# A perceiver kernel: the expert layer's router worked tile by tile, its slots inverted by matrix products, and its rows gathered and scattered per tile; key copies of the first batch on two queues

### What does this kernel compute?

```python
x = x + cross_attention(layernorm(x), ctx)             # 16 heads of 16
...
h = clip(residual + ctx @ Wo, -100, 100)               # end of the causal attention
hn = rmsnorm(h, ln2_w)                                 # 1024 rows of 256
probs = softmax(hn @ Wr)                               # 8 experts
topv, topi = top_k(probs, 2); topv = topv / sum(topv)
o[e] = (silu(hn @ Wg[e]) * (hn @ Wu[e])) @ Wd[e]       # hidden width 512
out = clip(h + sum over the two experts of topv * o, -100, 100)
x = x + out
```

### Which lines change?

In the first batch of the first cross attention, half of the first group's key copies are issued by ScalarE, all of them within the first block. In the expert layer, projection, clip, transposition, norm and logits are done tile by tile in one block together with the router; the norm's factor is applied to the logits, and the transposed h is not normed before the router. The rank of a row takes two products and a running sum on VectorE. Each choice's place is then turned into a one-hot row on VectorE, and 16 products give for each slot its row and its share. Normed rows are stored once to DRAM in row order. Per slot tile GpSimd gathers the rows from there and scatters the weighted results to one of two halves of a DRAM buffer; empty slots read row 0 and write a spare row. At the end the halves are loaded with plain transfers in four units, added, and each unit of x is stored as it is ready. TensorE reads 5 of the 23 expert numbers ahead and the others within the loop. The DRAM buffer for slots is no longer filled with zeros.

```diff
@@ -616,7 +616,8 @@
                     sp.wait_ge(query_stored, 16 * 2 * len(q_units))
                     load_q(sp, 0, 0)
                     sp.wait_ge(keys_split, CHUNKS_PER_GROUP)
-                    stack_keys(sp, 0)
+                    for n in range(GROUP_PAIRS // 2):
+                        stack_keys(sp, n)
                     sp.wait_ge(others_loaded, 16 * 5)
 
...
@@ -723,6 +724,9 @@
                         act.wait_ge(query_done, i + 1)
                         nc.scalar.activation(parts[0][:, m, half * BANK:(half + 1) * BANK], q_psum[:, i % 2, :], ACT.Identity,
                                              bias=bq[:, m:m + 1]).then_inc(high_ready, 1)
+                    act.wait_ge(keys_split, CHUNKS_PER_GROUP)
+                    for n in range(GROUP_PAIRS // 2, GROUP_PAIRS):
+                        stack_keys(act, n)
 
 
         with ExitStack() as first:
@@ -787,10 +791,9 @@
                         load_ctx(sp, b + 3, 1 - parity)
                     store_values(sp, b + 1, 1 - parity)
 
-                for n in range(1, PAIRS):
-                    if n == GROUP_PAIRS:
-                        store_shared(sp, 0)
-                        sp.wait_ge(keys_split, K_UNITS)
+                store_shared(sp, 0)
+                sp.wait_ge(keys_split, K_UNITS)
+                for n in range(GROUP_PAIRS, PAIRS):
                     stack_keys(sp, n)
                 load_q(sp, 1, 1)
                 sp.wait_ge(projection_done, U)
...
         dense_block(core, "alibi_v", value_tasks(nc, xn_t, wv, v), key_block_copies(core, k_t))
-        self_attention_block(core, "alibi", q_t, v, bias, bv, heads_t,
-                             [(core.slot_in.rearrange("(i p) n -> p i n", p=P), core.zeros[:].unsqueeze(1).to_broadcast([P, SLOT_TILES, DIM]))], bo)
+        self_attention_block(core, "alibi", q_t, v, bias, bv, heads_t, [], bo)
         add_projection(core, "alibi_out", heads_t, CHUNKS, wo, x)
 
...
         with core.block() as block:
-            block.sync(bulk)
+            @block.sync
+            def _(sp):
+                sp.dma_start(ranks[:], dram["ranks"]).then_inc(ranks_loaded, 16)
+                for e in range(EXPERTS):
+                    if e == FIRST_EXPERTS:
+                        sp.wait_ge(rows_ready, TILES)
+                    sp.dma_start(w_in[:, e], dram["expert_in"][e]).then_inc(weights_loaded, 16)
+                    sp.dma_start(w_out[:, e], dram["expert_out"][e]).then_inc(weights_loaded, 16)
 
             @block.tensor
             def _(pe):
-                for t in range(TILES):
+                def project(t):
+                    if t >= 3:
+                        pe.wait_ge(added, t - 2)
+                    for k in range(CHUNKS):
+                        last = nc.tensor.matmul(projected[t % 3][:, 0, 0:DIM], heads_t[:, k, t * P:(t + 1) * P], wo[:, k, :],
+                                                start=k == 0, stop=k == CHUNKS - 1)
+                    last.then_inc(projected_ready, 1)
+
+                def turn(t):
+                    pe.wait_ge(h_ready, t + 1)
+                    if t >= 2:
+                        pe.wait_ge(turned_moved, t - 1)
+                    for c in range(CHUNKS):
+                        last = nc.tensor.transpose(turned[t % 2][:, 0, c * P:(c + 1) * P], h[:, t, c * P:(c + 1) * P], core.ident[:])
+                    last.then_inc(turned_ready, 1)
+
+                def weigh_experts(t):
+                    pe.wait_ge(turned_moved, t + 1)
                     for k in range(CHUNKS):
                         last = nc.tensor.matmul(logits[:, t, :], hn_t[:, k, t * P:(t + 1) * P], router[:, k, :],
                                                 start=k == 0, stop=k == CHUNKS - 1)
-                last.then_inc(logits_ready, 1)
+                    last.then_inc(logits_ready, 1)
+
+                for t in range(TILES + 2):
+                    if t < TILES:
+                        project(t)
+                    if 1 <= t <= TILES:
+                        turn(t - 1)
+                    if t >= 2:
+                        weigh_experts(t - 2)
+                pe.wait_ge(ranks_loaded, 16)
                 pe.wait_ge(chosen_ready, 1)
-                nc.tensor.matmul(rank.rearrange("p t e -> p (t e)"), earlier_row, chosen[:].rearrange("p t e -> p (t e)"),
-                                 start=True, stop=False, skip_group_check=True)
-                for t in range(TILES):
-                    last = nc.tensor.matmul(rank[:, t + 1:, :], every_row,
-                                            chosen[:, t, :].unsqueeze(1).to_broadcast([P, TILES - t, EXPERTS]),
-                                            start=False, stop=t == TILES - 1, skip_group_check=True)
+                for i, rows in enumerate((every_row, earlier_row)):
+                    last = nc.tensor.matmul(rank[:, i], rows, chosen[:], start=True, stop=True)
                 last.then_inc(rank_ready, 1)
+                for c in range(PICKS):
+                    pe.wait_ge(row_of_ready, c // R_UNITS + 1)
+                    last = nc.tensor.matmul(filled, row_of[:, c, :], filling[:, c].rearrange("p i n -> p (i n)"),
+                                            start=c == 0, stop=c == PICKS - 1)
+                last.then_inc(filled_ready, 1)
 
             @block.scalar
             def _(act):
+                for t in range(TILES):
+                    act.wait_ge(turned_ready, t + 1)
+                    for c in range(CHUNKS):
+                        last = nc.scalar.activation(hn_t[:, c, t * P:(t + 1) * P], turned[t % 2][:, 0, c * P:(c + 1) * P],
+                                                    ACT.Copy, scale=core.ln2[:, c:c + 1])
+                    last.then_inc(turned_moved, 1)
+                act.wait_ge(spread_ready, 1)
+                nc.scalar.activation(spread[:, 1], spread[:, 0], ACT.Sqrt).then_inc(root_ready, 1)
                 act.wait_ge(shifted, 1)
                 nc.scalar.activation(prob[:], rest[:], ACT.Exp).then_inc(exp_done, 1)
+                act.wait_ge(projected_ready, TILES)
+                for t in range(TILES):
+                    nc.scalar.activation(hn[:, t, :], h[:, t, :], ACT.Copy, scale=rstd[:, t:t + 1]).then_inc(rows_ready, 1)
+                act.wait_ge(rows_ready, TILES)
+                act.dma_start(core.rows.rearrange("(p t) n -> p t n", p=P), hn[:]).then_inc(rows_stored, 16)
+                act.wait_ge(rows_stored, 16)
 
...
@@ -2248,11 +2322,34 @@
...
+                orders = core.order[:].unsqueeze(1).to_broadcast(shape)
+                for i in range(2):
+                    nc.vector.memset(sums[i][:, 0:5, :], 0.0)
+                for t in range(TILES):
+                    dve.wait_ge(projected_ready, t + 1)
+                    nc.vector.tensor_tensor(h[:, t, :], projected[t % 3][:, 0, 0:DIM], h[:, t, :], ALU.add).then_inc(added, 1)
+                    dve.wait_ge(added, t + 1)
+                    nc.vector.tensor_scalar(h[:, t, :], h[:, t, :], -LIMIT, LIMIT, ALU.max, ALU.min).then_inc(h_ready, 1)
+                    dve.wait_ge(h_ready, t + 1)
+                    nc.vector.bn_stats(stats[:, t, :], h[:, t, :]).then_inc(sums_done, 1)
+                for t in range(TILES):
+                    dve.wait_ge(sums_done, t + 1)
+                    nc.vector.bn_aggr(moments[:, t, :], stats[:, t, :]).then_inc(moments_ready, 1)
+                dve.wait_ge(moments_ready, TILES)
+                step(nc.vector.tensor_scalar(spread[:, 0], moments[:, :, 1], LN_EPS, None, ALU.add))
+                step(nc.vector.tensor_tensor(spread[:, 1], moments[:, :, 0], moments[:, :, 0], ALU.mult))
+                nc.vector.tensor_tensor(spread[:, 0], spread[:, 0], spread[:, 1], ALU.add).then_inc(spread_ready, 1)
...
+                step(nc.vector.tensor_tensor(scaled[:], logits, wide(rstd[:]), ALU.mult))
+                step(nc.vector.reduce_max(best[:], scaled[:], axis=AX))
+                nc.vector.tensor_tensor(rest[:], scaled[:], wide(best[:]), ALU.subtract).then_inc(shifted, 1)
                 dve.wait_ge(exp_done, 1)
                 remaining = prob
                 for choice in range(2):
...
+                dve.wait_ge(ranks_loaded, 16)
                 dve.wait_ge(rank_ready, 1)
+                at = slice(5, 5 + TILES)
+                step(nc.vector.tensor_copy(sums[0][:, at, :], rank[:, 0]))
+                for i, back in enumerate((1, 2, 4)):
+                    now, then = sums[i % 2], sums[1 - i % 2]
+                    step(nc.vector.tensor_tensor(then[:, at, :], now[:, at, :], now[:, 5 - back:5 - back + TILES, :], ALU.add))
+                upto = sums[1]
+                counts = upto[:, 4 + TILES, :]
...
                 step(nc.vector.tensor_scalar(best[:, 0:EXPERTS], starts[:], float(P), None, ALU.mult))
-                step(nc.vector.tensor_tensor(rest[:], rank[:, 0:TILES, :], best[:, 0:EXPERTS].unsqueeze(1).to_broadcast(shape), ALU.add))
```

(177 more changed lines are left out.)

101 lines of the change are left out of this document (42 added, 59 removed).

### What did one profiled run look like?

How to read it: one execution, slowest core, us unless ns; L and a number is a source line. 1 busy time by engine, 2 the same in 40 slices (tenths; PEclk the granted TensorE clock), 3 DMA queues, 4 the chain that set the end, 5 groups by cost and what they waited for, 6 DMA issues and landing times. The chain is left out here.

```text
span 2463.5 us, 39049 instructions
## 1 busy us (share of the span) xinstructions
PE 2193.6 (89%) x15444; PEld 1469.8 (60%) x15444; DVE 1263.0 (51%) x2221; ACT 999.3 (41%) x1861; POOL 311.4 (13%) x353
## 2 busy tenths in 40 slices
PE   6999999999999869999998899859999988785794
PEld 4777777777777655555545687635555544444462
DVE  3566565665655534545542434447777734463113
ACT  1555555555555533334331011116666654141221
POOL 2322223222232100000000000140000001001102
PEclk9999999999999879999998899959999999795897
DMA  6877767777677510000000312051222202115111
GB/s 183 194 178 179 175 154 178 179 179 177 152 172 170 116 39 16 6 6 11 1 0 8 154 69 83 15 95 23 34 35 32 26 21 67 39 18 220 58 48 65
DMA packets 107752, 220.14 MB, mean 89 GB/s; under 512 B 58818, under 2 KB 75211, under 8 KB 101844
## 3 DMA queue, kind: packets, MB, share of 16 engines
q1 hardware_dynamic: 106036, 213.44, 36.0%
q0 software_dynamic: 1536, 4.20, 0.5%
HBM read 91.08 MB, written 19.27 MB: 45 GB/s over the span
## 5 line engine op out<-in xcount | busy, mean ns | idle before, releaser
L906 DVE TENSOR_REDUCE L_xattn_maxima<-L_xattn_scores 128x1 f32<-128x1024 f32 (+1 forms) x256 | 253.6, 991 | 241.4 <-PE L_xattn_scores L829 241.1
L973 ACT ACTIVATE L_xattn_probs_t<-L_xattn_turned 128x1024 f32<-128x1024 f32 (+1 forms) x256 | 220.8, 863 | 336.8 <-PE L_xattn_turned L841 336.8
L1757 DVE TENSOR_REDUCE shared_half_maxima<-shared_ring 128x1 f32<-128x1024 f32 (+1 forms) x256 | 248.9, 990 | 107.0 <-PE shared_ring L1671 103.6
L1830 ACT ACTIVATE shared_exps<-shared_scores 128x512 f32<-128x512 f32 (+1 forms) x416 | 225.7, 594 | 122.1 <-PE shared_scores L1692 121.5
L985 ACT ACTIVATE L_xattn_probs<-L_xattn_scores,L_xattn_maxima 128x1024 f32<-128x1024 f32 (+1 forms) x256 | 235.6, 925 | 37.7 <-DVE L_xattn_maxima L909 37.7
L841 PE MATMUL L_xattn_turned<-ident,L_xattn_probs 128*128 128x128 f32 x1664 | 234.5, 281 | 12.4 <-ACT L_xattn_probs_t L973 11.4
L841 PEld LDWEIGHTS L_xattn_turned<-ident,L_xattn_probs 128*128 128x128 f32 x1664 | 197.7, 144 | 79.5 <-issue 46.7
L506 PE MATMUL L_xattn_projected<-L_xattn_wv,L_xattn_ctx 128*128 128x256 f32 x780 | 193.0, 389 | 0.0
L500 PE MATMUL L_xattn_projected<-L_xattn_ctx,L_xattn_wk 128*128 128x400 f32 x480 | 182.2, 502 | 0.0
L829 PE MATMUL L_xattn_scores<-L_xattn_k_stack,L_xattn_q_stack 128*128 128x512 f32 (+1 forms) x512 | 159.8, 393 | 18.5 <-ACT L_xattn_probs L985 9.4
L1692 PE MATMUL shared_scores<-shared_q,shared_k 128*128 128x512 f32 (+1 forms) x416 | 154.4, 449 | 6.5 <-DMA shared_q<-shared_max_rows 6.4
(11 more groups left out here) (368 smaller groups left out, 3053.5 us busy)
## 6 DMA issues: line engine op xcount, KB each, us to landing
L_xattn_k_stack<-L_xattn_k_part SPq DMA_DIRECT2D x512, 200.2 KB, 4.2
L_xattn_ctx<-in_ctx_t SPq DMA_DIRECT2D x16, 1602.0 KB, 6.8
ffn_task<-in_ffn_task SPq DMA_DIRECT2D x16, 1024.0 KB, 6.6
experts_w_in<-in_expert_in SPq DMA_DIRECT2D x8, 1024.0 KB, 11.2
shared_k<-k_scratch SPq DMA_DIRECT2D x64, 100.1 KB, 4.2
L_xattn_q_stack<-q_scratch SPq DMA_DIRECT2D x128, 32.0 KB, 1.9
k_scratch<-L_xattn_shared_part SPq DMA_DIRECT2D x128, 32.0 KB, 1.7
shared_q<-q_scratch SPq DMA_DIRECT2D x64, 64.0 KB, 4.5
```

Source lines behind the costliest of these rows:

```text
L906: nc.vector.reduce_max(maxima[n % 2][:, half:half + 1], cols, axis=AX).then_inc(halves_maxed, 1)
L973: nc.scalar.activation(probs_t[:, t:t + m, p * P:(p + 1) * P], turned_tiles[:, 0:m, :], ACT.Copy).then_inc(turned_moved, 1)
L1757: nc.vector.reduce_max(half_maxima[:, n, half:half + 1], ring_flat[:, HALF_STARTS[half]:HALF_STARTS[half + 1]], axis=AX).then_inc(ring_max ...
L1830: nc.scalar.activation(exps[n % 2][0:m, h * BANK:(h + 1) * BANK], scores[0:m, h, :], ACT.Exp, scale=SCALE).then_inc(exps_done, 1)
```

### How long did it take before?

| What | Value |
| --- | --- |
| median of three runs | 2466.04 us (2464.34 to 2466.07) |
| the profiled execution | 2465.39 us, its span 2463.5 us |
| TensorE products busy | 2193.6 us (89%) |
| VectorE busy | 1263.0 us (51%) |
| ScalarE busy | 999.3 us (41%) |
| GpSimd busy | 311.4 us (13%) |
| DMA, mean rate | 89 GB/s |
| granted TensorE clock, mean | 0.936 of full speed |

### What did the forecast say?

The prediction took the end to be set by a chain through a few engines: gains of 23 us ahead of the slot tiles, 11 behind the last result and 6 in the first batch, less 2 in the loop, 38 us: 2428 us, 2417 to 2442.

### What happened to the run time?

New time over old: 0.9843, so faster.

The kernel after takes 2428.12 us (median of four runs, 2423.62 to 2430.69), the kernel before 2466.06 us (2464.34 to 2469.93) in the same comparison: a ratio of 0.9843 (0.983 to 0.9856). It is faster by 37.9 us, 1.6%. The profiled execution took 2429.82 us, its span is 2427.9 us.

A forecast was written before the change was run, and what follows sets the result against it.

The forecast's parts named there:

- Ahead of the slot tiles: From the output projection's first product to the first tile's transposition: 66 us become about 43 us, a gain of 23 us.
- The price of the slots' inversion: Behind the ranks, VectorE's 4 us of today plus about 9 us for running sum, one-hot rows and last products.
- The loop: Slot tile loop, 139.2 us for 23 tiles, bound by TensorE: keeps its length; reading expert numbers costs 0 to 5 us.
- The rival: Slot tile loop: repeated spare-row scatters take GpSimd some 8 us a tile, losing 45 us, ending at 2473; slower 0.03.
- Behind the last result: From last result to span's end: 32.3 us become about 21 us, a gain of 11 us.
- The first batch: First cross attention: TensorE's 9.5 us standstill for late key copies gives back 6 us; the transfer rate keeps the rest.

### Why was the prediction right, and where its steps were off?

The forecast was 2428 us with 2417 to 2442, faster; the time is 2428.12 us. The total is closer than its parts: that it meets the forecast to 0.1 us is luck, as the last paragraph of this section shows.

- **Ahead of the slot tiles**, 66 us were to become 43: they became 43.65. This is the main cause, 22.3 us of the 37.9. Two things carry it. The 16 indirect scatters that GpSimd issued every 1.27 us before any slot tile could start gave way to one gather: 23.8 us became 3.1 us. With half of these transfers left out of the old kernel, the same wait fell by 9.4 us, so their pace was the price. And the three blocks up to the router's logits became one that works by tile: 29.1 us became 18.3 us. With the three blocks put back in the new kernel it took 2438.6 us, 10.5 us more, and the stretch ahead of the slot tiles 53.9 us; the 12.0 us from there to the 66 are what ranks, inversion and gather save.
- **The price of the slots' inversion** was mis-sized. VectorE's chain from the ranks to the slots was put at 13 us (4 us of old work and 9 us of new); it took 15.5 us (2246.26 to 2261.79), and VectorE stood 3.5 us of it waiting for TensorE's 32 product instructions. They ran at a granted clock of 0.50, the 1.2 GHz level, since TensorE had done only the ranks' four products in the 15 us before: 426 ns each. With eight products of no use in the gap they took 312 ns in the median and VectorE waited 2.0 us. The Trainium skill's page "TensorE: Matmul & The Clock Gate", section "What's actually happening", states that the clock has just two levels, 1.2 and 2.4 GHz; the trace agrees, since stretches without a change of clock show a granted 0.50 (all of this inversion) or 1.00 (the slot tile loop from its second tile on). That the work up to the logits took 18.3 us rather than 20, and the gather 3.1 rather than 3.5, paid most of it back.
- **The loop** was to lose 2 us by reading the expert numbers inside it. That step failed: a tile takes 5.82 us before and after, so the reads between products show no cost there. The 1.0 us that the loop did lose lies ahead of the first tile's hidden values (7.95 us for 6.98), where the granted clock was lower (0.58 instead of 0.70 over the first 8 us). The new code is not needed for it: the old kernel with half of its indirect transfers left out took 8.25 us there, at 0.54. The rival, that scatters which repeat the spare row hold the loop up, did not happen: GpSimd is busy 41.6 us in the loop's 140.2, and its scatters start 5.82 us apart, as the tiles do.
- **Behind the last result**, 32.3 us were to become 21: 21.5 us. The old end was 16 gathers at 1.26 us each with VectorE following; with eight of them left out of the old kernel it took 24.0 us. Scatters within the loop, units of two tiles and a store for each unit came together in the new end, and no run separates them.
- **The first batch** was to give back 6 us of a 9.5 us standstill, and the transfer rate was to keep the rest. It gave 6.35 us; with the copies issued as before, the new kernel took 2437.4 us, and the product stood at 63.8 us again. The size held, but the reason for the rest did not: the copies no longer held anything up. In the old kernel VectorE waited 10.5 us for them before it could overwrite the keys; in the new one it waited 1.4 us at that place, for TensorE's own products. What kept most of the rest (2.2 of 3.1 us) is a term to which the forecast gave no price: the block stays open until SyncE has issued its last copy, so the first scores came at 52.28 us instead of 50.06. The DMA engines were full meanwhile, so their rate bears on it only through these issues. With all copies on SyncE the block stayed open longer and the same product came 4.0 us later, counted from the same start, at nearly the same rate (202 to 205 GB/s against 206 to 236). ScalarE's queue began at 36.3 us, 3.5 us ahead of that, since SyncE has query loads to issue first.

The sum of the forecast, 38 us, meets the medians' 37.9 us, but the two traces differ by 35.6. The missing 2.3 us need not be part of the change: the cross attention after its first batch took 801.8 us in the trace before and 804.4 us in another execution of the same code, 2.6 us more. Which execution is traced moves the sum by that much. So the forecast came out exact because the loss of 2.9 us between the places, for which it had no term, was made up by a loop that lost 1.0 us and not 2, by 0.35 us more in the first batch, and by medians that lie 2.3 us further apart than the two traces.

### What carries over to other kernels?

Where an engine must issue a row of indirect transfers before any consumer can start, count its pace (1.27 us for each 128 rows of 1 KB here) and ask whether the index can be inverted, so that each tile fetches its own rows: 11.7 us more of index work bought back 20.7 us of waiting. Ask also whether blocks that each pass over all tiles can be merged by tile: here three of them, 29.1 us, became 18.3 us. A second queue helped here because it started 3.5 us earlier, and hardly by its rate, since the DMA engines were full with one queue too; and the issues themselves held a block open.

### What did the runs show of the hardware that was not expected?

- An indirect transfer of 128 rows of 1 KB keeps GpSimd for 0.97 us, and lands later: the last scatter begins at 2407.79 and the load that waits for it is issued 3.2 us later, at 2410.97. The Trainium skill's page "Perfetto Trace Analysis", section "DMA Instruction — SWDGE (GPSIMD)", says that the profiler ends such an instruction when the last descriptor is generated and not when the data has moved; this trace agrees, as the instruction ends 2.2 us ahead of that load.
- The last scatter waits for the one before it: the last result was ready at 2406.85, and its scatter started 0.9 us later, released by the landing of the one before it.
- Reading one number from SBUF into TensorE's registers in each tile left the tile at 5.82 us.
- The same code's cross attention took 801.8 us in one execution and 804.4 in another; TensorE's waits that nothing in the profile explains came to 2.7 us in the first and 4.7 in the second. What causes them was not tried.
